# Expert choice of the first layer on two halves of the tokens, with the reload of its sums regrouped across the engines

## Time and profile before

| what | value |
|---|---|
| time, median of 3 | 866.3 us (861.32 to 866.75) |
| the profiled execution: time, span | 866.32 us, 864.6 us |
| TensorE busy, VectorE busy, share of the span | 85%, 49% |
| granted TensorE clock, mean | 0.918 |
| VectorE, last index cast of the choice (L1827) starts | 307.40 us |
| GpSimd, first gather (L534) | 309.13 us |
| VectorE scales the first pair's rows (L1849); GpSimd's first scatter (L542) | 324.29 us; 325.84 us |
| GpSimd's last scatter; reload of X and XN is issued (L419) | 376.13 us; 379.89 to 383.87 us |
| TensorE counts edges (L1188) | 363.77 us, for 23.45 us |
| GpSimd casts the edge counts (L554), 8 tiles | 384.35 us, for 7.88 us |
| granted clock 300 to 309, 309 to 315, 315 to 325, 374 to 396 us | 0.67, 0.50, 0.91, 0.50 |

### The profile page before, as it was taken

One profiled execution on the slowest core, in us unless ns is written; L12 is line 12 of the kernel. 1 busy time (PEld: TensorE's weight loads), 2 busy tenths in 40 slices (PEclk: granted clock), 3 DMA queues, 4 the chain that ended last, 5 costly groups with the idle time before them and its releaser, 6 DMA issues.

```text
span 864.6 us, 12463 instructions
## 1 busy us (share of the span) xinstructions
PE 737.0 (85%) x3757; PEld 475.6 (55%) x3757; DVE 427.5 (49%) x924; ACT 282.4 (33%) x717; POOL 173.4 (20%) x169
## 2 busy tenths in 40 slices
PE   4799996999999759996889899999649898788785
PEld 3333443877876324493367788888525555354332
DVE  6587786504675922159253586432684112111137
ACT  3787875215513212201222353401212332222110
POOL 1012212000031433345100000000024544233110
PEclk9899998999987969956899999999759999899898
DMA  8600000000008359772010001000899999989734
GB/s 272 205 0 0 1 0 0 1 1 1 1 1 326 122 184 346 232 238 112 1 49 3 1 0 50 1 1 1 312 404 346 406 408 404 399 318 407 317 127 173
DMA packets 51156, 133.35 MB, mean 154 GB/s; under 512 B 9466, under 2 KB 10378, under 8 KB 51104
## 3 DMA queue, kind: packets, MB, share of 16 engines
q1 hardware_dynamic: 43984, 120.06, 36.6%
q0 software_dynamic: 7120, 12.61, 5.0%
HBM read 120.31 MB, written 20.97 MB: 163 GB/s over the span
## 4 chain that ended last, share of the span: by engine, by line
PE 67%; DVE 13%; DMA 11%; issue 3%; SPq 2%; ACT 2%; POOL 1%; ACTq 0%; DVEq 0%; POOLq 0%
PE PS L964 15%; PE PS L931 5%; PE PS L996 5%; PE PS L1054 4%; PE PS L1056 4%; PE PS L1392 4%; DMA W<-in_L_ffn_W_dram 4%; PE PS L1322 3%; PE PS L1066 3%; PE PS L1188 3%; PE PS L1381 3%; PE PS L1085 2%; DMA later<-in_L_ffn_W_dram 2%; PE PS L1087 2%; DMA CT<-in_L_ffn_W_dram 2%
## 5 line engine op out<-in xcount | busy, mean ns | idle before, releaser
L569 POOL DMA_INDIRECT XN<-tok_scratch,rows_i x31 | 31.9, 1029 | 239.6 <-DVE rows_i L2001 224.6
L931 PE MATMUL PS<-ident,XN 128*128 128x128 f32 x274 | 51.6, 319 | 30.3 <-DVE XN L1566 22.9
L1669 DVE TENSOR_SCALAR XN<-iota_h,edge_c 128x1024 f16 x156 | 66.9, 491 | 20.4 <-PE PS L1056 16.2
L931 PEld LDWEIGHTS PS<-ident,XN 128*128 128x128 f32 x274 | 39.9, 194 | 60.8 <-issue 50.6
L1054 PE MATMUL PS<-XN,B 128*128 x156 | 60.5, 388 | 7.2 <-ACT B L694 4.0
L1056 PE MATMUL PS<-XN,B 128*128 x156 | 60.4, 387 | 0.0
L1871 DVE COPY B<-PS 128x512 f32<-128x512 f32 x31 | 21.4, 691 | 74.4 <-PE PS L1381 46.3
L635 ACT ACTIVATE sd<-mv,epsc 128x1 f32<-128x1 f32 x40 | 11.6, 291 | 125.2 <-DVE mv L1551 95.9
L577 POOL DMA_INDIRECT chosen_scratch<-B,rows_i x31 | 31.2, 1007 | 88.3 <-DVE B L1871 75.0
L511 POOL TENSOR_TENSOR X<-X,BC 128x512 f32<-128x512 f32 x16 | 22.4, 1403 | 125.0 <-DVE XN L1566 117.7
L964 PE MATMUL PS<-W_hi,XT_hi 128*128 128x512 f32 x96 | 39.1, 407 | 2.2 <-DVE later L1919 2.2
(11 more groups left out here) (388 smaller groups left out, 1667.0 us busy)
## 6 DMA issues: line engine op xcount, KB each, us to landing
later<-in_L_ffn_W_dram SPq DMA_DIRECT2D x48, 512.0 KB, 11.3
W<-in_L_ffn_W_dram SPq DMA_DIRECT2D x42, 512.0 KB, 13.8
CT<-in_L_ffn_W_dram SPq DMA_DIRECT2D x40, 512.0 KB, 15.6
later<-in_L_ffn_w_dram SPq DMA_DIRECT2D x20, 512.0 KB, 7.9
W<-in_L_ffn_w_dram SPq DMA_DIRECT2D x12, 512.0 KB, 9.9
CT<-chosen_scratch SPq DMA_DIRECT2D x8, 512.0 KB, 7.2
W<-in_L_mix_w_qkv_dram SPq DMA_DIRECT2D x3, 1024.0 KB, 11.7
X<-in_x_dram SPq DMA_DIRECT2D x4, 512.0 KB, 5.7
```

Of the source, the lines that this page charges most:

```text
L569: pool.indirect_dma_start(G1[u], None, toks[1], bass.IndirectOffsetOnAxis(ap=rows_i[:, 0, c:c + 1], axis=0), bounds_check=N - 1, oob_is_er ...
L931: return pe.transpose(PS[0:w, bank, c0:c0 + rows], in_, ident[0:rows, 0:rows])
L1669: ins = dve.tensor_scalar(onehot_s[:, ds((v & 1) * 4 + j, 1), :], iota_h[:, :], edge_c[:, 0, ds(group * 4 + j, 1)], None, ALU.is_equal)
```

```diff
-        sc0 = sb("sc0", [E0, CAP])
-        ix0 = sb("ix0", [E0, CAP], U32)
-        ixf0 = sb("ixf0", [E0, CAP])
-        ic0 = sb("ic0", [CAP, E0], I32)
+        sc0 = sb("sc0", [2 * E0, CAP])
+        ix0 = sb("ix0", [2 * E0, CAP], U32)
+        ixf0 = sb("ixf0", [2 * E0, CAP])
+        ic_odd = sb("ic_odd", [CAP, PAIRS], I32)
...
+        PTW = B1[0:2 * E0, 2048:2048 + N // 2]
+        turned = B1[:, 2560:2560 + P]
...
-            sp.wait_ge(*count("zeros_ready", 1))
-            sp.dma_start(accs[1].rearrange("(t p) d -> p t d", p=P),
-                         zero_f[:, :].unsqueeze(1).to_broadcast([P, T, D])).then_inc(S("acc_out"), 16)
...
-            sp.wait_ge(*count("rows_added", T))
+            sp.wait_ge(*count("x_biased1", T))
             sp.dma_start(accs[0].rearrange("(t p) d -> p t d", p=P), X[:, :, :]).then_inc(S("acc_out"), 16)
+            sp.wait_ge(*count("rows_scaled", T))
+            sp.dma_start(accs[1].rearrange("(t p) d -> p t d", p=P), XN[:, :, :]).then_inc(S("acc_out"), 16)
...
-            for m in range(T):
-                pool.wait_ge(*count("x_biased1", m + 1))
-                pool.wait_ge(*count("rows_scaled", m + 1))
-                pool.tensor_tensor(X[:, m, :], X[:, m, :], XN[:, m, :], ALU.add).then_inc(S("rows_added"), 1)
...
+            pool.wait_ge(*count("ic0_ready", 2))
...
-            for m in range(T):
-                if m == 0:
-                    pool.wait_ge(*count("ey_ready0", PAIRS))
-                pool.tensor_copy(AT[:, m, :], CT[:, m, :]).then_inc(S("counts_rounded"), 1)
             pool.wait_ge(*count("biases_added", 1))
+            pool.wait_ge(*count("xn_ready2", T))
             bias(2, 3)
...
-            norm(2, 1)
-            for m in range(T):
+            act.wait_ge(*count("ey_ready0", PAIRS))
+            for m in range(T):
+                act.activation(AT[:, m, :], CT[:, m, :], ACT.Copy).then_inc(S("counts_rounded"), 1)
+
+            def round_rows(m):
                 act.wait_ge(*count("h_ready1", m + 1))
                 act.activation(H_hi[:, m, :], PS[:, 4 + m % 4, :], ACT.Copy).then_inc(S("h_rounded1"), 1)
+
+            norm(2, 1, lambda m: round_rows(m - 2) if m >= 2 else None)
+            for m in range(T - 2, T):
+                round_rows(m)
...
-                if i == 1:
-                    pe.wait_ge(*count("probs_ready0", 1))
-                    for m in range(T):
-                        ins = tr(m // 4, (m % 4) * P, PR[:, m, 0:E0], E0)
-                    ins.then_inc(S("pT_ready"), 1)
                 if i == 3:
                     pe.wait_ge(*count("logit_shifted0", 1))
                 for k in range(K):
+                    if i == 0 and k == 2:
+                        pe.wait_ge(*count("probs_ready0", 1))
+                        for m in range(T // 2):
+                            ins = tr(0, m * P, PR[:, m, E0:3 * E0], 2 * E0)
+                        ins.then_inc(S("pT_ready"), 1)
...
             for m in range(T):
+                if m == 3:
+                    pe.wait_ge(*count("top_ready", 1))
+                    for b in range(2):
+                        for a, best_of in enumerate((ixf0, sc0)):
+                            ins = pe.matmul(PS[b * CAP:(b + 1) * CAP, 1, 2 * a * PAIRS:2 * (a + 1) * PAIRS], best_of[:, :],
+                                            ident[0:2 * E0, b:2 * E0:2], start=True, stop=True, skip_group_check=True)
+                    ins.then_inc(S("scT_ready"), 1)
+                if m == 4:
+                    pe.wait_ge(*count("top_ready", 2))
+                    pe.matmul(PS[:, 2, 0:2 * PAIRS], turned, best[:, :, 1, :], start=True, stop=True,
+                              skip_group_check=True).then_inc(S("scT_ready"), 1)
...
-            pe.wait_ge(*count("top_ready", 1))
-            tr(0, 0, ixf0[:, :], CAP)
-            for b in range(2):
-                pe.matmul(PS[b * CAP:(b + 1) * CAP, 1, 0:PAIRS], ixf0[:, :], ident[0:E0, b:E0:2], start=True, stop=True,
-                          skip_group_check=True)
-                ins = pe.matmul(PS[b * CAP:(b + 1) * CAP, 1, PAIRS:2 * PAIRS], sc0[:, :], ident[0:E0, b:E0:2], start=True,
-                                stop=True, skip_group_check=True)
-            ins.then_inc(S("scT_ready"), 1)
-
             pe.wait_ge(*count("rows_scaled", T))
             pe.wait_ge(*count("ic0_ready", 1))
+            pe.matmul(PS[0:CAP, 5, 0:PAIRS], ident[:, CAP:P], chosen, start=True, stop=True,
+                      skip_group_check=True).then_inc(S("scT_ready"), 1)
...
                 pe.wait_ge(*count("xT_done2", m + 1))
+                if m == 3:
+                    pe.wait_ge(*count("deg_done", 2))
...
                 transposes(2, m)
-                if 1 <= m <= 4:
+                if m >= 1:
                     wn_rows(m - 1)
-            for m in range(4, T):
-                wn_rows(m)
+            wn_rows(T - 1)
...
+                halves = PR[:, 0:T // 2, E0:3 * E0].rearrange("p m (h e) -> p h m e", h=2)
+                dve.tensor_tensor(halves, pr.rearrange("p (h m) e -> p h m e", h=2),
+                                  pr_[:, :].rearrange("p (h m) -> p h m", h=2).unsqueeze(3).to_broadcast([P, 2, T // 2, w]),
+                                  ALU.mult).then_inc(S(f"probs_ready{n}"), 1)
...
-            both = PS[0:E0, 0:2, :].rearrange("p a b -> p (a b)")
-            step(dve.tensor_copy(PT, both))
-            step(dve.tensor_copy(PTW, both))
-            settle()
 
             for r in range(CAP // 8):
                 s8 = sc0[:, r * 8:(r + 1) * 8]
-                step(dve.max(s8, PTW))
-                settle()
-                step(dve.max_index(ix0[:, r * 8:(r + 1) * 8], s8, PTW))
-                settle()
-                step(dve.match_replace(PTW, s8, PTW, -1.0))
+                left = PTW if r else PS[0:2 * E0, 0, :]
+                step(dve.max(s8, left))
+                settle()
+                step(dve.max_index(ix0[:, r * 8:(r + 1) * 8], s8, left))
+                if r < CAP // 8 - 1:
+                    step(dve.match_replace(PTW, s8, left, -1.0))
                 settle()
 
             dve.tensor_copy(ixf0[:, :], ix0[:, :]).then_inc(S("top_ready"), 1)
             dve.wait_ge(*count("scT_ready", 1))
-            step(dve.tensor_copy(ic_pair[:, :], PS[:, 1, 0:PAIRS]))
-            step(dve.tensor_copy(sc_pair[:, :], PS[:, 1, PAIRS:2 * PAIRS]))
-            step(dve.tensor_copy(ic0[:, :], PS[0:CAP, 0, 0:E0]))
+            dve.tensor_copy(best.rearrange("p a h e -> p (a h e)"), PS[:, 1, 0:4 * PAIRS]).then_inc(S("top_ready"), 1)
+            dve.wait_ge(*count("top_ready", 2))
+            dve.wait_ge(*count("scT_ready", 2))
+            index_b, score_b = PS[:, 2, 0:PAIRS], PS[:, 2, PAIRS:2 * PAIRS]
+            step(dve.tensor_tensor(first_half, best[:, 1, 0, :], score_b, ALU.is_ge))
+            step(dve.scalar_tensor_tensor(index_gap, best[:, 0, 0, :], -float(N // 2), index_b, ALU.add, ALU.subtract))
+            step(dve.tensor_tensor(sc_pair[:, :], best[:, 1, 0, :], score_b, ALU.max))
+            settle()
+            step(dve.tensor_tensor(index_gap, index_gap, first_half, ALU.mult))
+            settle()
+            step(dve.scalar_tensor_tensor(ic_pair[:, :], index_b, float(N // 2), index_gap, ALU.add, ALU.add))
+            step(dve.scalar_tensor_tensor(chosen, index_b, float(N // 2), index_gap, ALU.add, ALU.add))
             settle()
             dve.engine_nop().then_inc(S("ic0_ready"), 1)
+            dve.wait_ge(*count("scT_ready", 3))
+            dve.tensor_copy(ic_odd[:, :], PS[0:CAP, 5, 0:PAIRS]).then_inc(S("ic0_ready"), 1)
...
-            dve.wait_ge(*count("deg_ready", T + 1))
-            dve.reciprocal(rcnt[:, :], PS[:, 7, 0:T]).then_inc(S("deg_done"), 1)
...
-            norm(2, add_routed)
-
-            for m in range(T):
+            def split_rows(m):
                 dve.wait_ge(*count("h_rounded1", m + 1))
                 dve.tensor_tensor(H_lo[:, m, :], PS[:, 4 + m % 4, :], H_hi[:, m, :].bitcast(F32), ALU.subtract
                                   ).then_inc(S("h_done1"), 1)
+
+            def after_tile(m):
+                if m == 0:
+                    dve.wait_ge(*count("deg_ready", T + 1))
+                    dve.reciprocal(rcnt[:, :], PS[:, 7, 0:T]).then_inc(S("deg_done"), 1)
+                if m >= 3:
+                    split_rows(m - 3)
+
+            norm(2, add_routed, after_tile)
+            for m in range(T - 3, T):
+                split_rows(m)
```

More of the change, by code:

```diff
@@ L267, in build @@
         SHT = B1[:, 0:2048].rearrange("p (j n) -> p j n", j=HJ)
-        PT = B1[0:E0, 2048:3072]
-        PTW = B1[0:E0, 3072:4096]
+        PTW = B1[0:2 * E0, 2048:2048 + N // 2]
+        turned = B1[:, 2560:2560 + P]
+        best = B1[:, 2688:2688 + 4 * PAIRS].rearrange("p (a h e) -> p a h e", a=2, h=2)
+        first_half = B1[:, 2720:2720 + PAIRS]
+        index_gap = B1[:, 2728:2728 + PAIRS]
+        mirror = B1[:, 2736:2738]
+        chosen = B1[:, 2738:2738 + PAIRS]
```

(28 more changed lines are left out.)

## The result

The kernel after the change takes 837.05 us (median of four runs, 835.25 to 842.96) against 866.52 us before; the ratio is 0.968, 95% interval 0.9615 to 0.9745. The profiled execution took 837.82 us, with a span of 835.9 us and a mean granted clock of 0.932.

A forecast was written before the change was run, and what follows sets the result against it. The prediction took VectorE's choice to set its stage's end, with TensorE's own work the next limit. Gains of 13 + 4.7 + 7, about 25 us, less one for contention, gave 842 us, between 836 and 850 us.

The forecast's parts named there:

- TensorE's own work as the next limit: Choice of tokens: gathers fall in TensorE's shadow, its shared rows bound the stage; about 13 us in all.
- The step from an earlier start to an earlier end: Scatters, each pair waiting for the one before, start earlier, and so should their end, edge counting and reload.
- forecast for the clock: First transposes of gathered rows: with the clock still up they save about 1.5 us more.
- The rival that the store of the shared rows holds back the first scatter: Store waits for all shared rows, competes with gathers and weights; with engines waiting in turn, possibly 869 us.
- The reload, before its first transposes: First addition takes 5.39 us beside GpSimd's casts, a later one 0.68 us; casts on ScalarE save 4.7 us.
- The tile by tile products: First transposes behind the reload to the product with the edge counts: 36 us instead of 43.4 us, 7 us less.
- The stages behind the product with the edge counts: Later stages should follow one to one, passing on the earlier gain.
- the 1 us taken off for contention: Deduction of one us from the summed gain of about 25 us.

The follow-up runs named there:

- the choice part alone: The kernel after, with everything at the reload as in the kernel before; choice on two halves and second accumulator's new start stay: 850.52 us, ratio 0.9804.
- the reload alone: The kernel before, with only the work at the reload as in the kernel after; choice and accumulators unchanged: 854.76 us, ratio 0.9875.

## Why the prediction was right

837.05 us lies in the range of 836 to 850 us, 1 us above its lower end. The gain was forecast as 24 us and is 29.5 us by the medians. By the stages that the change touches it is 26.4 us in the profiled executions; another 3.4 us between them arose ahead of the changed stages, almost all of it by the granted clock, which no term of the forecast had.

- **Main cause: the choice of tokens left the path that sets the end.** Before, VectorE's eight rounds over a 16x1024 table (1.22 us a pass) ended at 307.4 us, and TensorE, done with the shared rows at 299 us, first had gathered rows at 312.9 us. With 32 rows of 512 columns a pass takes 0.68 us. The rounds end 21.3 us behind the shared expert's first product instead of 40.9 us, the first gather is issued 27.2 us behind it instead of 42.6 us, and the gathered rows are there before TensorE asks for them. The prediction put this at 13 us by taking TensorE's own work as the next limit. From the shared expert's first product to the reload (the reading back of both accumulators) the profiled kernels took 113.4 us before and 100.1 us after, 13.3 us less; five more kernels with the same choice took 96.9 to 99.4 us. With this part alone, and the reload as before, the kernel took 850.5 us against 867.0 us (ratio 0.9804, 0.9751 to 0.9857). This part is the choice on two halves together with the new start of the second accumulator; no run has one without the other. Before, GpSimd added the shared rows until 301.07 us, 34.6 us behind the shared expert's first product, and its gathers stand behind these additions in its program. An estimate from these rows: with the two halves alone the first gathered rows would have landed 38.7 us behind that product (34.6 us, 0.3 us to the issue and 3.8 us to land), against 46.4 us before and 33.8 us after. So some 5 of the 12.7 us would be the second accumulator's, which the forecast didn't name as a condition.
- **The step from an earlier start to an earlier end held.** From the first scatter to the reload lie 54.05 us before and 54.97 us after, and 52.8 to 54.4 us in the six other kernels: each pair of scatters waits for the one before, so the whole chain moves. Of the gain in front, the first transposes came 12.7 us earlier (forecast: 12 us), the first pair took 1.6 us less up to its scatter (forecast for the clock: 1.5 us), and the scatters gave back 0.9 us. The rival that the store of the shared rows holds back the first scatter did not come true. It was close: the store of the shared rows, which the second accumulator now starts from, was issued at 296.66 us and took 10.8 us, and the first scatter was released by it at 307.45 us, 0.06 us after VectorE had the first pair's rows ready (306.64 us and 0.75 us of work). The first scatter waited for both, so a store that lands later would delay it; no run tried that.
- **The reload, before its first transposes: forecast 4.7 us, measured 6.7 us (16.1 to 9.5 us).** The prediction put the whole excess of the first addition, 5.39 us for 0.68 us of work, down to GpSimd's casts of the edge counts and moved them away. That VectorE waited for TensorE's edge counting as well was overlooked: in the kernel before, its reciprocal started only at 387.26 us, at the end of the counting, while the first rows of both accumulators had landed at 380.30 + 5.0 = 385.3 us. The change moved this wait behind the first tile, 2 us more. That is the missing term. The two causes are also not separate as the sum has them: with the choice part and the casts on ScalarE alone the stretch is 10.3 us, with the reciprocal moved alone 9.7 us, with both 9.5 us, with neither 16.2 us. Each alone takes off 5.9 or 6.5 of the 6.7 us: without the casts on GpSimd a late addition isn't held up, and an addition that doesn't wait for the edge counting comes in early in the casts and loses only 0.1 to 0.3 us there. When the casts were put back on GpSimd in the kernel after, the stretches up to the product with the edge counts grew by 2.4 us only. So the casts cost 4.7 us only together with the late addition. The wait for the edge counting in the kernel before:

```profile
387.26 0.21 DVE L1855 RECIPROCAL rcnt<-PS 128x8 f32<-128x8 f32 x1 [8.89 <-PE PS L1188]
```

- **The tile by tile products: forecast 7 us, measured 6.4 us (43.35 to 36.93 us).** The products with wn now follow their transposes, where half of them had been bunched at the end. With only the splits put back behind the normalisation, the stretch was 42.8 us. 3.7 us of this gain are left where the clock stayed up, beside two pauses of TensorE of 3.2 us together that are gone; up to 2.7 us are the clock, which was 0.70 in the 8 us that hold these pauses in the kernel before and 1.00 in the same stretch with the choice part alone. The five kernels with the splits behind took 40.5 to 43.4 us and the two with the tile by tile products and the casts on ScalarE 36.9 and 37.4 us, so the gain is 3 to 6 us, by the execution.
- **What stands outside the sum.** 3.4 us of the difference between the two spans arose before the shared expert's first product. That stretch took 262.8 to 268.2 us among eight profiled executions, and 267.0 us with the choice part alone, in which the change's only edit to it, the missing store of zeros, is made too. All but 0.4 us arose behind 144 us, with the granted clock at 0.56 and 0.59 in the 8 us from 248 us before, and at 0.93 and 1.00 after; so it is taken for variation between executions. The stages behind the product with the edge counts took 425.2 us before and 426.3 us after: the earlier gain arrived at the end to within 1.1 us, as forecast. The median lies 5 us below the 842 us forecast. 2 us are the missing wait; against it the tile by tile products fell 0.6 us short, and the 1 us taken off for contention can't be told from what equal stages vary by. The largest item is what arose in front, 3.4 us between the two profiled executions. Its share of the medians isn't known, and that the median still lies within the range owes something to luck.

The two parts add up within the spread: the choice alone saved 16.4 us, the reload alone 12.2 us, both 29.5 us.

## What to carry to other kernels

When a serial chain on one engine sets a stage, look for the engine that waits for it and what it could do meanwhile: the gain ends where that engine's own work becomes the limit. Here that sum forecast 13 us, and 13.3 us were measured. Look at the engine that hands the result on, too: a chain that ends earlier gains nothing while that engine is still at other work. An instruction that is long for its shape has a second question behind it: not only who holds it up, but what made it come at that moment; moving a wait that stands ahead of it can be worth as much as moving the other engine's work. Cut all traces at the same instructions, since the same code in front can vary by several us and hide or feign a part of a gain.

## What the runs showed of the hardware

- **GpSimd's casts and VectorE's additions.** A cast from SBUF to SBUF takes 0.985 us (eight in 7.88 us). An addition of two SBUF operands that came 0.60 or 0.82 us behind the start of the first cast was through 1.58 us behind that start in both kernels, about one cast and its own 0.6 us; from then on the two engines took turns and the eight casts took 9.76 us. One that came 2.79 or 3.03 us behind it stood until the last of the eight was over and ended 0.54 to 0.55 us later, after 5.64 and 5.39 us. The statistics, which read one operand, took 0.69 us beside the casts as without them. The Trainium skill, page "SBUF — State Buffer", sections "Who interferes with whom" and "Summary: rules for kernel authors", says that a VectorE instruction with two SBUF inputs contends with a GpSimd instruction that reads SBUF, and that the second one to issue is blocked until the first finishes. The contention agrees with these traces, and so does the length of the block in the two early cases, one cast; in the two late cases it doesn't, where it spans about five casts. Why a late addition doesn't get in between two casts and an early one does stays open; it was not tried.
- **The granted clock after a short pause** is not the same from one execution to the next: in the 8 us that hold the same pauses of 1.21 and 1.99 us it was 0.70 before, 0.79 with the splits behind the normalisation, and 1.00 with the choice part alone, with TensorE busy for 4.80 of 8 us in each. The 32 products behind these pauses took 16.69, 15.36 and 13.97 us.
- **A pass of the choice** (the search for the eight largest of each row) goes by the columns and not by the elements: 16 rows of 1024 take 1.22 us, 32 rows of 512 take 0.68 us, and from PSUM as long as from SBUF (0.69 us).
